# Linear attention: rotary products on VectorE alone, residual and splits by halves, four score buffers, heads in fours, chunk 1's taps moved

## What was changed

- The cosine multiplication of all features is one VectorE instruction; GpSimd has only the clearing of the heads' buffer left.
- The pointwise product signals after each two of its four column blocks; residual, high part and low part of xc are done in halves.
- The masked scores have four buffers in place of two. TensorE does two query parts and then four heads, twice, where it did two heads and one query part, four times. Two key parts instead of one stand ahead of the spreading of the reciprocals. VectorE normalises chunk i + 2 between the fourth and the fifth mask.
- Ahead of the loop, chunk 1's normalisation, transposes, taps and split stand before the rotary step of chunk 0. The output weights WO come into the memory of the four score buffers at the start, and are split last, after the loop's first pass.

```diff
@@ buffers
-        scores = [fr.sbuf(f"scores{i}", [P, HEADS_PER_CHUNK, P]) for i in range(2)]
+        score_rows = fr.sbuf("scores", [P, RING, HEADS_PER_CHUNK, P])
+        scores = [score_rows[:, i] for i in range(RING)]
-        stage = [staged(keep, n) for n in range(2)]
+        raw_w = [staged(keep, n % 2) for n in range(WO)] + [score_rows[:].rearrange("p i j n -> p (i j n)").rearrange("p (k n) -> p k n", n=D)]
@@ gpsimd
-            pool.wait_ge(s["small_in"], 16 * SMALL)
-            for n in range(CHUNKS):
-
-                pool.wait_ge(s["rope_step"], 4 * n + 1)
-                times_cos(nc.gpsimd, q, slice(1, DC)).then_inc(s["cos_done"], 1)
-                pool.wait_ge(s["rope_step"], 4 * n + 3)
-                times_cos(nc.gpsimd, k, slice(1, DC)).then_inc(s["cos_done"], 1)
-                if n == 0:
-
-                    pool.wait_ge(s["stage_lo"], 6)
-                    nc.gpsimd.memset(heads, 0.0).then_inc(s["heads_zero"], 1)
+            pool.wait_ge(s["stage_lo"], WO)
+            nc.gpsimd.memset(heads, 0.0).then_inc(s["heads_zero"], 1)
@@ tensor
-                project(PW, ps_b, side_hi, side_lo, s["pw_ps"])
+                for e in range(DC):
+                    mm = project_part(PW, ps_b, side_hi, side_lo, e)
+                    if e % 2:
+                        mm.then_inc(s["pw_ps"], 1)
...
-                if i >= 0:
-                    score(i)
-                    for n in range(STEPS):
-                        head(i, n)
-                        if after and n % 2:
-                            query_part(i + 1, n // 2)
-                else:
+                if i < 0:
+                    transpose_norm(1)
                     for e in range(DC):
                         query_part(0, e)
+                else:
+                    score(i)
+                    for part_of in range(2):
+                        if after:
+                            query_part(i + 1, 2 * part_of)
+                            query_part(i + 1, 2 * part_of + 1)
+                        for n in range(4 * part_of, 4 * part_of + 4):
+                            head(i, n)
                 if after:
                     key_part(i + 1, 0)
+                    key_part(i + 1, 1)
                 if i >= 0:
                     spread_reciprocals(i)
                 if after:
-                    for e in range(1, DC):
-                        key_part(i + 1, e)
-                if i + 2 < CHUNKS:
+                    key_part(i + 1, 2)
+                    key_part(i + 1, 3)
+                if i >= 0 and i + 2 < CHUNKS:
                     transpose_norm(i + 2)
@@ scalar
             weight_hi(WQ)
+            weight_hi(WK)
             act.wait_ge(s["half_done"], 1)
...
                     if first:
-                        weight_hi(WK)
+                        norm_copy(1)
+                        own_tap(1)
                         weight_hi(WG)
...
-                if not first:
+                if first:
+                    conv_hi(1)
+                else:
                     act.wait_ge(s["norm_done"], i + 1)
...
-                    if first:
-                        weight_hi(WO)
...
                     act.activation(v[:], ps_d[:], copy).then_inc(s["v_done"], 1)
+                if first:
+                    weight_hi(WO)
@@ vector
             weight_lo(WQ)
+            norm(1)
+            weight_lo(WK)
...
                 if after:
-                    residual(n)
+                    residual(n, 0)
+                    xc_low(n, 0)
+                    residual(n, 1)
+                if not first:
+                    mask(i, 0)
+                if after:
+                    xc_low(n, 1)
                 if first:
-                    xc_low(0)
-                    weight_lo(WK)
-                    norm(1)
                     weight_lo(WG)
+                    taps(1)
+                    conv_lo(1)
                 else:
-                    mask(i, 0)
-                    mask(i, 1)
-                    if after:
-                        xc_low(n)
-                    for m in range(2, STEPS):
+                    for m in range(1, RING):
                         mask(i, m)
                     if i + 2 < CHUNKS:
                         norm(i + 2)
+                    for m in range(RING, STEPS):
+                        mask(i, m)
...
-                times_cos(dve, z, slice(0, 1)).then_inc(s["cos_done"], 1)
-                dve.wait_ge(s["rope_step"], 4 * n + 2 * at + 2)
-                dve.wait_ge(s["cos_done"], 4 * n + 2 * at + 2)
+                dve.tensor_tensor(all_seq(z), all_seq(z), every_seq(cos), ALU.mult).then_inc(s["rope_step"], 1)
+                dve.wait_ge(s["rope_step"], before + 3)
                 dve.tensor_tensor(z[:], z[:], swap[:], ALU.add).then_inc(s[("rope_q", "rope_k")[at]], 1)
...
-                    if first:
-                        weight_lo(WO)
                 if not first:
                     mix(i)
                 if after:
                     phi_q(n)
                     phi_k(n)
-                if i + 2 < CHUNKS:
+                if first:
+                    weight_lo(WO)
+                elif i + 2 < CHUNKS:
                     taps(i + 2)
                     conv_lo(i + 2)
@@ mask: wait for the buffer
-                if n >= 2:
-                    dve.wait_ge(s["heads_ps"], STEPS * i + n - 1)
+                if n >= RING:
+                    dve.wait_ge(s["heads_ps"], STEPS * i + n - RING + 1)
+                elif not i:
+                    dve.wait_ge(s["stage_lo"], WO + 1)
```

More of the change, by code:

```diff
@@ L561, in linear_attention @@
         PW, WQ, WK, WG, WV, WO = range(6)
+        RING = 4
         late_hi = fr.sbuf("late_hi", [P, 2 * DC, D], F32R)
@@ L616, in linear_attention @@
                  "half_done xn_done xnT_ps xT_done conv_step y_hi_done y_lo_done pw_ps xc_done xc_hi_done xc_lo_done "
-                 "gate_x_done delta_done q_ps q_raw k_ps k_raw v_ps v_done rope_step cos_done rope_q rope_k "
+                 "gate_x_done delta_done q_ps q_raw k_ps k_raw v_ps v_done rope_step wo_in rope_q rope_k "
                  "phi_sum exq_step exk_step phi_q phi_k gate_ps gate_done scores_ps masked heads_ps den_done rec_done spread_ps "
@@ L633, in every_seq @@
             return table[:].unsqueeze(1).to_broadcast([P, DC * CSEQ, SEQ])
[L635 to L639, removed]
         def head_rows(j):
@@ L648, in _ @@
         def _(sp):
-            for n in range(1, 6):
+            for n in range(1, WO):
                 if n >= 2:
                     sp.wait_ge(s["stage_lo"], n - 1)
-                    sp.dma_start(stage[n % 2], dram["attn_w"][n].rearrange("(k p) n -> p k n", p=P)).then_inc(stage_in[n % 2], 16)
+                    sp.dma_start(raw_w[n], dram["attn_w"][n].rearrange("(k p) n -> p k n", p=P)).then_inc(stage_in[n % 2], 16)
                 else:
@@ L658, in _ @@
                         sp.dma_start(t[:], dram[name]).then_inc(s["small_in"], 16)
+                    sp.dma_start(raw_w[WO], dram["attn_w"][WO].rearrange("(k p) n -> p k n", p=P)).then_inc(s["wo_in"], 16)
             def x2_out(i):
@@ L730, in query_part @@
                     weight_split(WQ, n)
-                    pe.wait_ge(s["xc_lo_done"], n + 1)
+                    pe.wait_ge(s["xc_lo_done"], 2 * n + 2)
                 mm = project_part(WQ, ps_b, main_hi, main_lo, e)
@@ L766, in head @@
                     rows = slice(j * HEAD, (j + 1) * HEAD)
-                    pe.matmul(wide(ps_d)[rows, c, toks], v[:, t, h * HEAD:(h + 1) * HEAD], scores[n % 2][:, j, :],
+                    pe.matmul(wide(ps_d)[rows, c, toks], v[:, t, h * HEAD:(h + 1) * HEAD], scores[n % RING][:, j, :],
                               start=True, stop=True)
@@ L770, in head @@
                     rows = slice(j * HEAD, (j + 1) * HEAD)
-                    mm = pe.matmul(ps_a[rows, 0, toks], ones_strip[:, DC - 1 - c:DC - 1 - c + HEAD], scores[n % 2][:, j, :],
+                    mm = pe.matmul(ps_a[rows, 0, toks], ones_strip[:, DC - 1 - c:DC - 1 - c + HEAD], scores[n % RING][:, j, :],
                                    start=c == 0, stop=c == DC - 1)
@@ L850, in weight_hi @@
             def weight_hi(n):
-                if n >= 2:
+                if n == WO:
+                    act.wait_ge(s["wo_in"], 16)
+                elif n >= 2:
                     act.wait_ge(stage_in[n % 2], 16 * (n // 2))
-                act.activation(weight(n)[0], stage[n % 2], copy).then_inc(s["stage_hi"], 1)
+                act.activation(weight(n)[0], raw_w[n], copy).then_inc(s["stage_hi"], 1)
             def norm_copy(n):
@@ L872, in conv_hi @@
                 if n:
-                    act.wait_ge(s["pw_ps"], n)
+                    act.wait_ge(s["pw_ps"], 2 * n)
                 if n >= 2:
@@ L878, in xc_high @@
             def xc_high(n):
-                act.wait_ge(s["xc_done"], n + 1)
-                act.activation(main_hi[:], xc[n % 3][:], copy).then_inc(s["xc_hi_done"], 1)
```

(31 more changed lines are left out.)

## What the kernel has to compute

```python
y = xp[:, 0:Tv] * w_dw[:, 0] + xp[:, 1:Tv + 1] * w_dw[:, 1] + xp[:, 2:Tv + 2] * w_dw[:, 2]
y = jnp.einsum('btd,ed->bte', y, w_pw)
x = x + y
qkv = jnp.einsum('btd,ed->bte', x, w_qkv).reshape(Bv, Tv, 3, H, Dh)
q, k, v = (qkv[:, :, 0], qkv[:, :, 1], qkv[:, :, 2])
...
q = _apply_rope(q, sin, cos)
k = _apply_rope(k, sin, cos)
q_phi = jax.nn.elu(q) + 1.0
k_phi = jax.nn.elu(k) + 1.0
kv = k_phi[..., :, None] * v[..., None, :]
kv_prefix = jnp.cumsum(kv, axis=1)
k_prefix = jnp.cumsum(k_phi, axis=1)
num = jnp.einsum('bthd,bthdm->bthm', q_phi, kv_prefix)
denom = jnp.sum(q_phi * k_prefix, axis=-1, keepdims=True)
attn = num / (denom + 1e-06)
attn = attn.reshape(Bv, Tv, d)
attn = jnp.einsum('btd,ed->bte', attn, w_o)
delta = x - jnp.concatenate([x[:, :1], x[:, :-1]], axis=1)
gate = jax.nn.sigmoid(jnp.einsum('btd,ed->bte', delta, w_gate) + b_gate)
x = x + gate * attn
```

## Baseline

| | before |
|---|---|
| median of 3 runs | 2471.08 us (2468.95 to 2473.71) |
| profiled execution, its own time | 2471.81 us |
| its span in the profile | 2470.0 us |
| TensorE matmul (PE) busy | 2356.4 us, 95% |
| TensorE weight load (PEld) busy | 1936.8 us, 78% |
| VectorE (DVE) busy | 1644.7 us, 67% |
| ScalarE (ACT) busy | 1132.8 us, 46% |
| GpSimd (POOL) busy | 50.1 us, 2% |

### Its profile

How to read it: one execution, slowest core, us unless ns; L and a number is a source line. 1 busy time by engine, 2 the same in 40 slices (tenths; PEclk the granted TensorE clock), 3 DMA queues, 4 the chain that set the end, 5 groups by cost and what they waited for, 6 DMA issues and landing times.

```text
span 2470.0 us, 34898 instructions
## 1 busy us (share of the span) xinstructions
PE 2356.4 (95%) x13344; PEld 1936.8 (78%) x13344; DVE 1644.7 (67%) x2638; ACT 1132.8 (46%) x1707; POOL 50.1 (2%) x21
## 2 busy tenths in 40 slices
PE   5999959999968999999999999999999999999999
PEld 3776658998856888888888888888888888777777
DVE  6666566787756666566657596666576666857764
ACT  3333344454436353545454555444454545545452
POOL 0000010110010000000000000000000000000000
PEclk8999979999987999999999999999999999999999
DMA  9776320000021111111111111111111111111211
GB/s 370 283 278 259 148 74 10 10 14 14 10 72 55 60 52 64 56 64 52 60 43 65 43 60 48 60 47 60 43 56 52 51 56 52 43 47 52 85 35 43
DMA packets 49249, 188.38 MB, mean 76 GB/s; under 512 B 7248, under 2 KB 7504, under 8 KB 45008
## 3 DMA queue, kind: packets, MB, share of 16 engines
q1 hardware_dynamic: 49104, 186.36, 21.4%
HBM read 177.95 MB, written 8.39 MB: 75 GB/s over the span
## 4 chain that ended last, share of the span: by engine, by line
PE 65%; DVE 4%; issue 1%; ACT 1%; DMA 0%; SPq 0%; DVEq 0%; ACTq 0%
PE ff_ps_down L83 11%; PE ff_ps_down L85 11%; PE ff_ps_down L84 11%; PE ff_ps_up L83 10%; PE ff_ps_up L85 10%; PE ff_ps_up L84 10%; PE ff_ps_lead L1336 1%; DVE r_lo L1755 1%; PE ff_ps_up L1356 1%; DVE ff_stats L1683 0%; PE ff_ps_lead L1328 0%; DVE x_res L1831 0%; PE ff_ps_up L1336 0%; DMA ff_stage<-x_scratch 0%; DVE x_res L1826 0%
## 5 line engine op out<-in xcount | busy, mean ns | idle before, releaser
L83 PE MATMUL ff_ps_up<-r_hi,ff_up_hi 128*128 128x512 f32 x1120 | 450.8, 403 | 13.1 <-ACT ff_stage L1552 12.0
L85 PE MATMUL ff_ps_up<-r_hi,ff_up_lo 128*128 128x512 f32 x1120 | 438.8, 392 | 0.0
L84 PE MATMUL ff_ps_up<-r_lo,ff_up_hi 128*128 128x512 f32 x1120 | 438.4, 391 | 0.0
L83 PE MATMUL ff_ps_down<-ff_down_hi,ff_hid_hi 128*128 128x512 f32 x864 | 340.0, 393 | 0.0
L85 PE MATMUL ff_ps_down<-ff_down_hi,ff_hid_lo 128*128 128x512 f32 x864 | 336.6, 390 | 0.0
L84 PE MATMUL ff_ps_down<-ff_down_lo,ff_hid_hi 128*128 128x512 f32 x864 | 336.2, 389 | 0.0
L1831 DVE SCALAR_TENSOR_TENSOR x_res<-ff_ps_down,ff_share,x_res 128x512 f32<-128x512 f32 x256 | 191.8, 749 | 187.2 <-PE ff_ps_down L85 184.7
L1812 DVE TENSOR_TENSOR ff_hid_lo<-ff_stage,ff_hid_hi 128x512 fp32r<-128x512 f32 x320 | 220.6, 689 | 138.3 <-ACT ff_stage L1572 136.0
L83 PEld LDWEIGHTS ff_ps_up<-r_hi,ff_up_hi 128*128 128x128 f32 x1120 | 212.2, 190 | 58.5 <-issue 10.9
L85 PEld LDWEIGHTS ff_ps_up<-r_hi,ff_up_lo 128*128 128x128 f32 x1120 | 211.7, 189 | 45.3
L84 PEld LDWEIGHTS ff_ps_up<-r_lo,ff_up_hi 128*128 128x128 f32 x1120 | 212.1, 189 | 42.3
(11 more groups left out here) (271 smaller groups left out, 4275.5 us busy)
## 6 DMA issues: line engine op xcount, KB each, us to landing
passing<-up_w SPq DMA_DIRECT2D x80, 512.0 KB, 3.4
passing<-down_w SPq DMA_DIRECT2D x80, 512.0 KB, 3.4
xa_ctxT<-ctxT SPq DMA_DIRECT2D x16, 2056.0 KB, 8.2
passing<-ctxN SPq DMA_DIRECT2D x8, 2048.0 KB, 13.5
xa_ctxN<-ctxN SPq DMA_DIRECT2D x8, 2048.0 KB, 13.4
passing<-attn_w SPq DMA_DIRECT2D x6, 1024.0 KB, 5.1
x_res<-x SPq DMA_DIRECT2D x4, 1024.0 KB, 11.7
xa_ctxR<-ctxR SPq DMA_DIRECT2D x64, 64.0 KB, 11.4
```

The costliest lines, as they stand in the source:

```text
L83: pe.matmul(out, w_hi, m_hi, start=first, stop=False, skip_group_check=resumed)
L84: pe.matmul(out, w_hi, m_lo, start=False, stop=False, skip_group_check=resumed)
L85: return pe.matmul(out, w_lo, m_hi, start=False, stop=last, skip_group_check=resumed)
```

## Expected

TensorE was taken to bound later chunks, stopping only for VectorE's late low parts. Start 12, later chunks 10 and last chunk 0.5 us took 2471.1 to about 2448.5 us, range 2441 to 2457.

## Measured

Change in run time: -0.73%.

The kernel went from 2471.87 us (2468.73 to 2473.71, 6 runs) to 2453.97 us (2451.62 to 2454.50, 6 runs): a ratio of 0.9927, 95% interval 0.9916 to 0.9938. That is 17.9 us less, and inside the range that was given; the middle of the forecast was 5.5 us too low.

What follows compares the result with a forecast made beforehand.

Steps and rivals of the forecast that it cites:

- GpSimd stretched VectorE's products: Later chunks' rotary steps: GpSimd's work beside VectorE lengthens its products; full products there shorten the chain by 2 us a chunk.
- A later chunk: Seven later chunks: TensorE bounds the time, stopping only for VectorE's late low parts; 1.4 us saved each, 10 us together.
- the later spreading of the reciprocals: Later chunks: spreading stands one key part later and gives back 0.6 us of the gain.
- the wait ahead of the queries: Later chunks: the halves take this TensorE wait away, about 0.5 us per chunk.
- saved switches: Later chunks: heads in fours need a few switches less, worth 0.3 us.
- The start: First sum: moving chunk 1's taps ahead nearly removes a 13.1 us wait; 12 us net, halves of the first residual included.
- The last chunk: Last chunk, nothing between the heads: four score buffers save some 0.5 us.
- The way to the other side: Linear attention: products slow by themselves, full cosine adds 1 to 2 us per chunk, WO's split eats start gain; 2478 us; slower 0.03.

## Looking back

### Why the prediction was right in direction and range, and too low by 5.5 us

**The main cause of the gain is the rotary step.** Each later chunk is a closed round of TensorE's pointwise product (5.9 us), scores, queries and heads (12.5) and VectorE's work up to the next low part (27.3), together 45.75 of the 45.80 us that a chunk takes. Giving GpSimd, in the new kernel, its three quarters of the cosine back, and nothing else, took the kernel from 2454.0 to 2469.0 us and the chunk from 45.80 to 47.66. The cosine on VectorE as the only edit to the old kernel took it from about 2472 to 2457.5 us. In VectorE's part of the round this is the only thing that counted: it took 29.1 us in both kernels with GpSimd's products and 27.3 in the other ones.

**GpSimd stretched VectorE's products: right.** The forecast read one sine product of 2.87 us against 1.23 for its twin, and a quarter cosine of 2.08, as the price of GpSimd's work beside them, and put 2 us a chunk on it. It measured 1.86 on the period. The old trace shows how the time was lost, by GpSimd's cosine products of the queries and the keys (start us, us), and VectorE's subtraction and quarter cosine on either side of its sine product of the queries:

```profile
444.23 2.71 POOL L639 TENSOR_TENSOR la_q<-la_q,la_cos 128x768 f32<-128x768 f32 x1 [36.97 <-DVE la_swap L1008]
451.24 2.90 POOL L639 TENSOR_TENSOR la_k<-la_k,la_cos 128x768 f32<-128x768 f32 x1 [4.29 <-DVE la_swap L1008]
...
444.03 1.22 DVE L960 TENSOR_TENSOR la_side_lo<-la_exq,la_side_hi 128x1024 fp32r<-128x1024 f32 x1
...
447.95 0.41 DVE L639 TENSOR_TENSOR la_q<-la_q,la_cos 128x256 f32<-128x256 f32 x1
```

For the queries GpSimd ended at 446.94, and VectorE's sine product, begun at 445.16, ended at 448.03, which is one product (1.1 us) behind that. So VectorE's product looks like one that stood until GpSimd's was done, not like a slow one; the quarter cosine behind it, with GpSimd done, took 0.41 us. GpSimd's stood as well: for the keys it began at 451.24, just after a sine product of VectorE that began at 451.19 and ended at 452.42, and ended 1.72 us behind that. In the Trainium skill, "SBUF — State Buffer", section "SBUF: two separate sides", the two engines share a pair of ports under an exclusive lock that the first comer keeps for its whole instruction, against VectorE's instructions with two inputs in SBUF too. The trace agrees in both directions, and for the keys VectorE stood too: its quarter cosine, begun at 452.33, ended at 454.41, 0.27 us behind GpSimd's end at 454.14.

**A later chunk: the shorter chain was right, two of its other terms were not; 1.08 us and not 1.4.** The forecast said that TensorE bounds a later chunk, busy for 44.99 of 46.88 us, and stops only for VectorE's low parts. But the pieces of the round made 46.84 of those 46.88 us, so whatever lengthened a piece cost time in full. The forecast let the later spreading of the reciprocals return 0.6 us of the gain. It returned nothing: VectorE took 27.3 us from the denominator to the low part with two key parts ahead of the spreading as with one. The forecast also counted on the wait ahead of the queries (0.5) to vanish. The wait stayed at 0.5: the halves brought the low part forward, but with heads in fours the queries stand straight behind the scores, so they also ask for it sooner; with heads in twos in the new kernel the wait was gone. And with all four query parts ahead of the last head, scores to denominator took 12.53 us; it had been 11.78 before, and it was 11.14 with heads in twos in the new kernel. So the order that the forecast booked as 0.3 us of saved switches cost 1.22 us a chunk: with heads in twos the period was 44.58 us and the kernel took 2445.1 us, 8.9 less than the whole change; 3.0 us of that lay at the start. It isn't the grouping: with heads left in fours, one query part (1.44 us) moved behind the last of them and one key part behind the spreading, the kernel took 2442.8. And the cosine alone on the old kernel had a shorter chunk (45.23 us) than the whole change (45.80). The full round would have shown this, laid out with the old row beside the new; the forecast compared only where the spreading stands.

**The start: mis-sized, the largest miss.** The forecast gave 12 us for moving chunk 1's taps ahead of the rotary step, the halves of the first residual among it, since that took away one wait of 13.1 us. All parts of the change together made the stretch to chunk 0's denominator 8.2 us shorter. With the old start put back into the new kernel, chunk 0's denominator came 5.7 us later, and the kernel took 2458.5 us against 2454.0. With the taps moved, the long wait went, but TensorE ran into three others: 1.1 us for the split value weights, 2.4 for the gates' copy, and 4.0 ahead of chunk 1's queries, where 0.5 had been. After that one, when TensorE had been busy for 2.0 of 6 us, the granted clock was 0.72 of full speed in the mean of the next 6 us: 1.2 GHz, the lower of its two levels, for part of them and 2.4 GHz for the rest. The wait of 4.0 comes from WO's split: VectorE stood idle for 6.8 us until ScalarE made the high part, behind its copies of the heads and the values. The forecast had named this split and not priced it. With that high part made in a gap of ScalarE the denominator came 4.9 us sooner and the kernel took 2448.3 us. The order of heads and queries has a share in the same wait: with heads in twos, and WO's split as in the change, the denominator came 3.0 us sooner. No run had both, so how far the two overlap is open. How the 1.1 and the 2.4 us would divide was not tried.

**The last chunk: too small.** Four buffers were put at 0.5 us. The stretch between the last two denominators is 2.5 us shorter; with only the cosine moved it was 1.1 shorter (34.70 against 35.79). The other 1.4 us goes with the rest of the change, in which the eight masks of the last chunk ran without a pause (4.87 us in one go), where the second to fourth pair had each waited 0.2 to 0.3 us for the heads between; no run took the buffers alone.

**The way to the other side** assumed that the products of 2.87 and 2.08 us were slow by themselves. Full products of 1.22 us in the new trace rule it out. Of its three parts one was real: WO's split did eat into the gain of the start. The later spreading cost nothing.

**The sum.** The forecast added up 22.5 us. In the linear attention 17.2 came: 8.2 at the start for 12, 6.5 over six later periods and 2.5 in the last for 10 and 0.5 together. That the time fell inside the range owes something to errors that partly made up for each other: a return of 0.6 us a chunk that did not come, against 1.22 for the order of heads and queries that was booked as a gain.

### What to carry to other kernels

Before a reordering is priced, lay out the closed round that repeats, with the time of each piece and the engine that holds it; while that round sets the period, a piece of independent work put ahead of one of its steps costs its full length, even though it keeps TensorE busy. A wait taken away is worth what the next wait on the same engine leaves of it: after taking away one cause, walk forward and price each further wait, above all a one-time job such as a weight split that stands in an engine's queue ahead of the round. And look for a VectorE operation that takes more than twice its twin's time beside work on GpSimd: here doing GpSimd's share on VectorE made VectorE itself less busy.

### What the runs showed of the hardware

- GpSimd's products and VectorE's with two operands in SBUF followed one another, so each one's duration in the profile seems to hold its wait for the other: 2.87 for 1.22 us on VectorE, 2.08 for 0.41, and 2.90 on GpSimd where 1.72 lay behind VectorE's product. Three quarters of the cosine on GpSimd saved VectorE nothing: its busy time fell from 1644.7 to 1631.9 us when it took over the whole and nothing else was changed.
- What a wait of TensorE was worth stood nearer to the weight loads' row. PEld showed 1.7 us a chunk where PE showed 1.3, and 1.65 came back when the wait went. In the new kernel the same wait was 1.2 by PEld and 0.8 by PE, and 1.27 came back with the last query part moved behind the heads:

```profile
PEld la_ps_b L83 <- DVE la_side_lo L962: 1.2, 1, 1.2
...
PE la_ps_b L83 <- DVE la_side_lo L962: 0.8, 1, 0.8
```
